# The first round of a two-layer transformer kernel: rows read on chip, separate semaphores for two stores, rows normalised by two engines, mean magnitudes in other banks

**Trace summary.** The page is one execution under the profiler, slowest core; times in us unless marked ns, Lnnn a source line. Parts: engine busy times, 40 slices in busy tenths (PEclk is TensorE's granted clock), DMA queues, the critical chain, the costliest instruction groups (busy, mean ns, idle before and its releaser), DMA issues.

```text
span 699.9 us, 13689 instructions
## 1 busy us (share of the span) xinstructions
PE 663.8 (95%) x4306; PEld 596.2 (85%) x4306; DVE 522.9 (75%) x1300; ACT 384.6 (55%) x845; POOL 191.4 (27%) x306
## 2 busy tenths in 40 slices
PE   6588899999999999999999999999999788999997
PEld 4477688989888988989898889889898777999996
DVE  5379967777877778776778777787767988676773
ACT  4285745683765477456837664774568573133222
POOL 2022312320331133023203311330233383142213
PEclk9889999999999999999999999999999999999999
DMA  8400100110011000100100110010034019656330
GB/s 295 171 1 31 31 20 1 32 50 0 3 34 41 0 15 22 42 0 30 49 0 4 33 42 0 15 34 0 0 95 94 2 51 206 105 181 106 55 69 16
DMA packets 40436, 34.57 MB, mean 49 GB/s; under 512 B 5042, under 2 KB 39122, under 8 KB 40274
## 3 DMA queue, kind: packets, MB, share of 16 engines
q1 hardware_dynamic: 40402, 34.15, 19.1%
HBM read 24.18 MB, written 9.96 MB: 49 GB/s over the span
## 4 chain that ended last, share of the span: by engine, by line
PE 80%; DVE 10%; ACT 4%; issue 3%; DMA 2%; POOL 1%; SPq 1%; DVEq 0%; ACTq 0%
PE gp L1509 10%; PE gp L1511 10%; PE gp L1510 10%; PE tp L1515 9%; PE sc L1565 4%; PE sc L1567 4%; PE sc L1564 4%; PE sc L1872 4%; PE gp L1515 3%; PE sc L1511 2%; PE sc L1510 2%; PE sc L1509 2%; PE sc L1628 2%; PE tp L1640 2%; PE tp L1509 2%
## 5 line engine op out<-in xcount | busy, mean ns | idle before, releaser
L726 POOL TENSOR_SCALAR prob<-prob,rinv 128x1024 f32<-128x1024 f32 (+7 forms) x128 | 96.6, 756 | 220.2 <-DVE rinv L1194 220.2
L898 ACT ACTIVATE prob<-sc,nmax 128x1024 f32<-128x1024 f32 (+7 forms) x128 | 95.4, 745 | 89.2 <-DVE nmax L1189 89.0
L1515 PE MATMUL tp<-ident,prob 128*128 128x128 f32 x576 | 86.1, 276 | 1.3 <-DVE pT1l L1202 0.6
L1515 PEld LDWEIGHTS tp<-ident,prob 128*128 128x128 f32 x576 | 67.8, 141 | 14.3 <-DVE pT1l L1202 7.1
L1189 DVE CUSTOM_DVE_ANT_1 sc<-sc,mask 128x1024 f32<-128x1024 f32 (+1 forms) x64 | 65.9, 1030 | 18.7 <-PE sc L1567 18.3
L1202 DVE TENSOR_TENSOR pT1l<-tp,pT1h 128x512 fp32r<-128x512 f32 (+3 forms) x128 | 69.3, 583 | 2.9 <-ACT pT1h L907 2.0
L907 ACT ACTIVATE pT1h<-tp 128x512 fp32r<-128x512 f32 (+3 forms) x128 | 59.4, 519 | 17.3 <-PE tp L1515 17.3
L1509 PE MATMUL gp<-pT1h,vh 128*128 128x512 f32 (+2 forms) x128 | 48.9, 382 | 0.0
L1511 PE MATMUL gp<-pT1h,vl 128*128 128x512 f32 (+2 forms) x128 | 46.0, 359 | 0.0
L1510 PE MATMUL gp<-pT1l,vh 128*128 128x512 f32 (+2 forms) x128 | 46.0, 359 | 0.0
L747 POOL TENSOR_TENSOR xrow<-xrow,half 128x1 f32<-128x1 f32 x8 | 4.4, 546 | 143.6 <-DVE xrow L1167 143.6
(11 more groups left out here) (537 smaller groups left out, 2063.2 us busy)
## 6 DMA issues: line engine op xcount, KB each, us to landing
qk_scratch<-stagh SPq DMA_DIRECT2D x16, 256.0 KB, 3.1
st_q<-qk_scratch SPq DMA_DIRECT2D x16, 192.0 KB, 4.9
st_k<-qk_scratch SPq DMA_DIRECT2D x16, 192.0 KB, 5.1
raw_k<-in_L_attn_W_K_dram SPq DMA_DIRECT2D x8, 256.0 KB, 2.8
raw_q<-in_L_attn_W_Q_dram SPq DMA_DIRECT2D x8, 256.0 KB, 2.7
raw_v<-in_L_attn_W_V_dram SPq DMA_DIRECT2D x8, 256.0 KB, 3.2
raw_q<-in_L_attn_W_O_dram SPq DMA_DIRECT2D x8, 256.0 KB, 2.5
qk_scratch<-stagl SPq DMA_DIRECT2D x8, 256.0 KB, 3.3
```

The lines of the kernel that those rows point to most:

```text
L726: nc.gpsimd.tensor_scalar(prob[s % 4][:, 0:w], prob[s % 4][:, 0:w], rinv[:, s % 4:s % 4 + 1], 1.0, ALU.mult, ALU.mult).then_inc(pn_done, 1)
L898: nc.scalar.activation(prob_view(prob[s % 4], TILE[s]), score_view(sc[s % 2], TILE[s]), ACT.Exp, scale=-1.0, bias=nmax[:, s % 4:s % 4 + 1] ...
L1515: last = nc.tensor.transpose(g[:, k * P:(k + 1) * P], b, idn)
```

**Starting point.**

| | before |
|---|---|
| time, median of 3 runs | 700.73 us (700.34 to 701.99) |
| time of the profiled execution | 701.67 us |
| its span | 699.9 us |
| TensorE (PE) busy | 663.8 us (95%) |
| VectorE (DVE) busy | 522.9 us (75%) |
| ScalarE (ACT) busy | 384.6 us (55%) |
| GpSimd (POOL) busy | 191.4 us (27%) |
| mean granted TensorE clock | 0.985 of full speed |

**Reference program.**

```python
x = L0_attn_x                                   # 1 x 1024 x 256, f32
xn = _layernorm(x, axis=-1)
x = x + _L0_attn_ref(xn, W_K, W_Q, W_V, W_O)      # 16 heads of 128, causal softmax
      + _L0_ffn_ref(xn, w_fc, w_proj)             # rows normalised, quantised to 8 bits; ternary weights
xn = _layernorm(x, axis=-1)
x = x + _L1_attn_ref(xn, ...)                     # ternary qkv_w and proj_w, chunks of 128
      + _L1_ffn_ref(xn, ...)                      # experts, top 8
...
def ternarize_weights(w):
    gamma = jnp.mean(jnp.abs(w))
    return jnp.sign(jnp.round(w / (gamma + EPS))) * gamma
```

**Modification.**

1. The first row tile of the feed-forward is read from `xn` on chip, after the first row tile's normalisation, instead of from the fetched `xq_tile`.
2. The stores have a semaphore each: `xn_out` for the rows, `raw1_out` for the raw matrices. The store of the rows is issued before two weight loads that it followed; step 3 waits for it alone, and step 7 for the other.
3. x comes in three pieces (2, 2 and 4 tiles) instead of four. Of each half of the rows ScalarE normalises two tiles and VectorE the other two; before, ScalarE took the first four and VectorE the last four. The transposes wait for two tiles of each; the warming matmuls are placed anew.
4. `GM` and `GN` go to the unused second banks of the score tiles, which are empty from step 4 on; `GN` moves from step 11 to step 7. Scores 8 and 9 wait until they have been read.

```diff
--- before.py
+++ after.py
@@ -350,12 +350,12 @@
 
         FFN_STEPS = {"K00": 3}
 
-        FIRST_BESIDE = {**BESIDE, 5: ["GM", "Q11"], 10: [("AV01", 6, 8), "U0"], 11: [("AV00", 0, 2), "GN"],
+        FIRST_BESIDE = {**BESIDE, 5: ["GM", "Q11"], 7: ["GN"], 10: [("AV01", 6, 8), "U0"],
                         12: ["U1", "FT", ("AV00", 2, 4)], 13: ["K01", "U2", "U3"], 14: ["Q01", "U4"],
                         15: ["Wv", ("AV11", 0, 2), "U5"], 16: ["F0", "F1", ("AV11", 2, 4), "U6"], 17: ["U7"]}
-        FIRST_TILES = ["V0", "Q10", "K10", "V1", "K11", "GM", "Q11", "V2", "Wo", "V3", "Wq", "Wk", "AV01", "U0", "GN", "U1", "FT",
+        FIRST_TILES = ["V0", "Q10", "K10", "V1", "K11", "GM", "Q11", "V2", "Wo", "GN", "V3", "Wq", "Wk", "AV01", "U0", "U1", "FT",
                        "AV00", "K01", "U2", "U3", "Q01", "U4", "Wv", "U5", "F0", "F1", "U6", "U7", "AV11"]
-        FIRST_TILE_BANKS = [0, 1, 0, 1, 0, 0, 1, 0, 1, 0, 0, 0, 1, 0, 1, 4, 1, 0, 4, 5, 1, 5, 1, 1, 4, 4, 5, 1, 1, 0]
+        FIRST_TILE_BANKS = [0, 1, 0, 1, 0, 8, 1, 0, 1, 9, 0, 0, 0, 1, 0, 4, 1, 0, 4, 5, 1, 5, 1, 1, 4, 4, 5, 1, 1, 0]
 
         TERN_STEPS = {6: (0, 0), 7: (0, 1), 8: (0, 2), 9: (0, 3), 10: (1, 0), 11: (1, 1), 12: (1, 2), 13: (1, 3)}
 
@@ -373,9 +373,11 @@
         ROUND = Order(NAMES, ACT_READS, DVE_READS, BANKS)
         LAST = Order(LAST_TILES + AFTER_LAST, ACT_READS, DVE_READS, LAST_TILE_BANKS + BANKS_LAST)
         banks4 = [gp[0], gp[1], tp[0], tp[1]]
-        banks8 = [t[:] for t in banks4] + [sc[0][:, 1, :], sc[1][:, 1, :], sc[0][:, 0, :], sc[1][:, 0, :]]
+        banks = [t[:] for t in banks4] + [sc[0][:, 1, :], sc[1][:, 1, :], sc[0][:, 0, :], sc[1][:, 0, :],
+                                        sc[0][:, 1, :], sc[1][:, 1, :]]
+        banks8 = banks[:8]
         start = Round(START, banks8, 0, 0, 0)
-        first_round = Round(FIRST, banks8, START.n, START.na, START.nd)
+        first_round = Round(FIRST, banks, START.n, START.na, START.nd)
         FORE = [a + b - c for a, b, c in ((START.n, FIRST.n, ROUND.n), (START.na, FIRST.na, ROUND.na),
                                           (START.nd, FIRST.nd, ROUND.nd))]
 
@@ -400,7 +402,8 @@
             TG.append(TG[-1] + (2 if i >= 4 else 1))
         NTG = TG[-1]
         LAG = 3
-        WARM = (10, 1, 2)
+        WARM = (10, 4, 1)
+        X_PARTS = [(0, 2), (2, 4), (4, 8)]
         FSTEPS = 11
 
         XSTEPS = 11
@@ -554,9 +557,8 @@
                 sp.wait_ge(tern1_done, t + 1)
                 sp.dma_start(tern_dram.ap()[:, bass.ds(t, 1), :], below1[:].rearrange("p (a d) -> p a d", a=1)).then_inc(tern1_out, 16)
 
-            for n_ in range(4):
-                sp.dma_start(acc[:, 2 * n_:2 * n_ + 2, :], x[0].rearrange("(t p) d -> p t d", p=P)[:, 2 * n_:2 * n_ + 2, :])\
-                  .then_inc(x_in[n_], 16)
+            for n_, (t0, t1) in enumerate(X_PARTS):
+                sp.dma_start(acc[:, t0:t1, :], x[0].rearrange("(t p) d -> p t d", p=P)[:, t0:t1, :]).then_inc(x_in[n_], 16)
             sp.dma_start(wraw["k"][:], w_k[0:2].rearrange("a h d -> h a d")).then_inc(k_in, 16)
             load_q(0)
             sp.dma_start(wraw["v"][:], w_v[0:2].rearrange("a h d -> h a d")).then_inc(v_in, 16)
@@ -565,20 +567,19 @@
             sp.dma_start(raw_pr[:], w_proj.rearrange("(t p) f -> p t f", p=P)).then_inc(pr_in, 16)
             sp.dma_start(raw_l1a[:], qkv_w.rearrange("(t p) d -> p t d", p=P)).then_inc(raws_in, 16)
             sp.dma_start(raw_l1b[:], proj_w.rearrange("(t p) d -> p t d", p=P)).then_inc(raws_in, 16)
+            sp.wait_ge(xn_act, NT // 2)
+            sp.wait_ge(xn_done, NT // 2)
+            sp.dma_start(xn_dram.ap(), xn[:]).then_inc(xn_out, 16)
             sp.wait_ge(g_ready, start.ready("Wq"))
             load_o(0)
             sp.wait_ge(g_ready, start.ready("Wv"))
             load_kv(1)
-
-            sp.wait_ge(xn_act, NT // 2)
-            sp.wait_ge(xn_done, NT // 2)
-            sp.dma_start(xn_dram.ap(), xn[:]).then_inc(spill, 16)
             sp.wait_ge(raws_in, 32)
-            sp.dma_start(raw1_dram.ap()[:, 0:6, :], raw_l1a[:]).then_inc(spill, 16)
-            sp.dma_start(raw1_dram.ap()[:, 6:8, :], raw_l1b[:]).then_inc(spill, 16)
-            sp.wait_ge(spill, 48)
-            load_xq(0)
+            sp.dma_start(raw1_dram.ap()[:, 0:6, :], raw_l1a[:]).then_inc(raw1_out, 16)
+            sp.dma_start(raw1_dram.ap()[:, 6:8, :], raw_l1b[:]).then_inc(raw1_out, 16)
+            sp.wait_ge(raw1_out, 32)
             load_raw1(0)
+            sp.wait_ge(xn_out, 16)
 
             def prefetch(u, r, more):
                 for name in WITH_TILES:
@@ -706,11 +707,10 @@
 
             for c in range(NCH):
                 tiles = slice(c * NT // NCH, (c + 1) * NT // NCH)
-                pool.wait_ge(xvar_done, c + 2)
+                pool.wait_ge(xvar_done, 2 * c + 2)
                 nc.gpsimd.tensor_tensor(rstd[:, tiles], rstd[:, tiles], half[:, tiles], ALU.pow).then_inc(const_pool, 1)
-                if c == 0:
-                    pool.wait_ge(const_pool, 2)
-                    nc.gpsimd.tensor_tensor(rows[:, 2, tiles], rows[:, 2, tiles], rstd[:, tiles], ALU.mult).then_inc(xbias_done, 1)
+                pool.wait_ge(const_pool, c + 2)
+                nc.gpsimd.tensor_tensor(rows[:, 2, tiles], rows[:, 2, tiles], rstd[:, tiles], ALU.mult).then_inc(xbias_done, 1)
 
             def l1_thresholds():
                 pool.wait_ge(scales_done, 2)
@@ -915,7 +915,9 @@
                     if s >= 1 and (r is not last_round or s < 2 * NT - 1):
                         high(finished(s - 1, r), r)
                     if s == LAG and r is first_round:
-                        act.wait_ge(spill, 48)
+                        act.wait_ge(xn_out, 16)
+                    if s == 4 + LAG and r is first_round:
+                        act.wait_ge(raw1_out, 32)
                     if s >= LAG:
                         high_p(u, s - LAG)
                     if s not in EXP_FIRST:
@@ -965,13 +967,14 @@
                     magnitude(5, raw_l1a[:, 4:6, :])
                     magnitude(6, raw_l1b[:])
 
-            act.wait_ge(xbias_done, 1)
-            for t in range(NT // 2):
-                nc.scalar.activation(xn[:, t, :], acc[:, t, :], ACT.Identity, scale=rstd[:, t:t + 1],
-                                     bias=rows[:, 2, t:t + 1]).then_inc(xn_act, 1)
-                if t == 1:
-                    high(["Wk"], start)
-            high([x_ for x_ in START.names if x_ != "Wk"], start)
+            for c in range(NCH):
+                act.wait_ge(xbias_done, c + 1)
+                for t in range(4 * c, 4 * c + 2):
+                    nc.scalar.activation(xn[:, t, :], acc[:, t, :], ACT.Identity, scale=rstd[:, t:t + 1],
+                                         bias=rows[:, 2, t:t + 1]).then_inc(xn_act, 1)
+                if c == 0:
+                    high(["Wk"] + XT[:2], start)
+            high([x_ for x_ in START.names if x_ not in ["Wk"] + XT[:2]], start)
 
             after_act = [x_ for x_ in AFTER if x_ in ROUND.read_by_act]
             heads(0, first_round)
@@ -1081,19 +1084,27 @@
                     link(nc.vector.bn_aggr(mv[:, t, :], stats[:, t, :]), False)
                 settle()
 
+            def centred(c):
+
+                dve.wait_ge(const_pool, c + 2)
+                for t in range(4 * c + 2, 4 * c + 4):
+                    nc.vector.tensor_scalar(xn[:, t, :], acc[:, t, :], mv[:, t, 0:1], rstd[:, t:t + 1],
+                                            ALU.subtract, ALU.mult).then_inc(xn_done, 1)
+
             for c in range(NCH):
                 tiles = range(c * NT // NCH, (c + 1) * NT // NCH)
                 for n_ in range(2):
-                    dve.wait_ge(x_in[2 * c + n_], 16)
+                    dve.wait_ge(x_in[n_ if c == 0 else 2], 16)
                     for t in tiles[2 * n_:2 * n_ + 2]:
                         link(nc.vector.bn_stats(stats[:, t, :], acc[:, t, :]), False)
+                    if c and n_ == 0:
+                        centred(0)
                 settle()
                 for t in tiles:
                     link(nc.vector.bn_aggr(mv[:, t, :], stats[:, t, :]), False)
                 settle()
                 of_half = slice(tiles[0], tiles[-1] + 1)
-                if c == 0:
-                    nc.vector.tensor_scalar(rows[:, 2, of_half], mv[:, of_half, 0], -1.0, None, ALU.mult).then_inc(xvar_done, 1)
+                nc.vector.tensor_scalar(rows[:, 2, of_half], mv[:, of_half, 0], -1.0, None, ALU.mult).then_inc(xvar_done, 1)
                 nc.vector.tensor_scalar(rstd[:, of_half], mv[:, of_half, 1], EPS_LN, None, ALU.add).then_inc(xvar_done, 1)
 
             def low(names, r):
@@ -1145,21 +1156,22 @@
                                                op1=ALU.subtract).then_inc(tern_done, 1)
 
             low(["Wk"], start)
-            dve.wait_ge(const_pool, 3)
-            for t in range(NT // 2, NT):
```

(37 more changed lines are left out.)

**Estimate beforehand.** In the first head pair nothing bounds the kernel but a wait for the fetched row tile. Gains of 8.0 + 1.5 + 0.5 + 0.3 = 10.3 us turn 700.7 into 690.4 us, range 687.5 to 693.8.

**After the run.** Change in run time: -1.4%.

| | before | after |
|---|---|---|
| time, median of 4 runs each | 701.36 us (700.34 to 702.09) | 691.30 us (690.53 to 692.35) |
| ratio | | 0.9859, 95% interval 0.9838 to 0.9879 |
| span of the profiled execution | 699.9 us | 688.8 us |
| TensorE waiting for VectorE's `vl` at the first kT1 projection | 8.0 us | 0 |

The kernel is 10.1 us faster by the medians. The spans of the two profiled executions lie 11.1 us apart, and this difference arises in the first round, as will be seen.

The account below looks back on a forecast made before the run.

Parts of the forecast that it names:

- The main cause: a pause of all engines: First head pair: VectorE waits for the fetched row tile before the score maxima, TensorE stands still; on-chip reading gains 8.0 us.
- What the pause was made of: First head pair: raw matrices' store lands, then the row tile is fetched back; on-chip reading takes store and fetch off the path.
- The clock behind the pause: The 10 us after the standstill: granted clock 0.70 becomes mostly full speed; ScalarE busy 8.60 us, so 1.5 of 3 us gained.
- The sums of magnitudes: Their 1.42 us wait for a bank goes with empty score banks; ScalarE and VectorE limit steps around it: 0.5 us gained.
- The start: Row normalisation on two engines: first half about 1 us earlier, second half later, clock 0.66 either way; 0.3 us net gain.
- The stores in time for step 3 and step 7: Stores sharing DMA engines with weight loads: rows' store lands before step 3 asks, raw matrices' store before step 7.
- The way to a slower kernel: Rows' store lands at 32.5 us, ScalarE and VectorE stand as long at step 3, start costs 2 us: 702.7 us; slower 0.01.
- The shift would reach the end: After the first round: TensorE is busy nearly throughout, so a shift of the first round should reach the kernel's end.

**Why the prediction was right.**

The prediction was 690.4 us, by 10.3 us of gain; measured were 691.3 us and 10.1 us. Its steps:

- **The main cause: a pause of all engines, 8.0 us.** The prediction said that in the first head pair VectorE waited for a row tile fetched back from DRAM, in front of the score maxima; that TensorE stood from 27.74 to 35.74 us for it; and that all of this would go. It did. With only the row read on chip, and nothing else of the change, the kernel took 691.24 us against 701.24 for the kernel before, which is the whole gain within the spread of the runs. In its trace the first kT1 projection follows the scores without a gap.
- **What the pause was made of.** The prediction named store and fetch together. With the fetch kept, a semaphore for each store and the rows' store issued 9.2 us earlier, the kernel took 694.48 us and TensorE still waited 1.9 us. So 6.1 us of the pause were the shared semaphore and the late store together, and 1.9 us were the trip through DRAM. In the trace of the kernel before, the rows' store had landed 3.9 us before the fetch was issued; for that time the fetch waited only for the 1 MB of raw matrices, which it does not read. Splitting the semaphore and issuing the store earlier cures most of the pause, reading on chip cures all of it, and doing both (with the rest of the change, 691.30 us) is worth no more than reading on chip alone (691.24 us).
- **The clock behind the pause, 1.5 us.** The prediction read a mean granted clock of 0.70 over the ten us behind the pause and took half of the 3 us. From the trace of the kernel before to that of the kernel with only the row read on chip, the stretch from the first score maximum to the end of the first round shrank by 9.5 us, the pause and 1.5 us more. But the kernel before with its pause filled with 36 matmuls kept the clock at 1.00 behind the pause and was only 0.5 us faster by the median (ratio 0.9992, 0.9978 to 1.0006). Its profiled run lost the clock again at 48 us; it was the slowest of ten, and the others have no trace. That the pause costs clock is shown; what this is worth is between 0 and 1.5 us.
- **The sums of magnitudes, 0.5 us.** The prediction expected most of the 1.42 us wait to come back elsewhere. With only this part undone, the stretch from the first score maximum to the end of the first round took 53.7 us against 53.0 in the changed kernel's first profile, and 54.4 in its second, which lost the clock. The times were 692.72 us against 690.96 in runs side by side, with overlapping intervals of the ratios, and 0.95 us of the distance of these two profiles lay in front of the first score maximum, where this part does not act. So the medians have the predicted sign, and the size is open. The move took away 2.4 us of waits, the prediction having counted only the first bank's, and 1.5 us of it turned at once into other waits of TensorE for VectorE.
- **The start, 0.3 us: the rows came as predicted, the clock did not.** The prediction held that the first half of the rows would come about 1 us earlier and the second half later, and that the clock would be at 0.66 from 10 to 15 us either way. The granted clock was 1.00 there after the change, and the first scores came 1.33 us earlier (19.75 against 21.08 us). That is more than the start's own work. The old start, in the run of the kernel with only the row read on chip, was granted 1.00 too, and against it the new start has the first half's transposes 1.31 us earlier (9.32 against 10.63 us), the second half's 0.23 us later (12.22 against 11.99 us), and the first maximum 0.37 us earlier. The other 0.96 us are the clock's: by as much the kernel with only the row read on chip, whose start is the old one, had its first maximum ahead of the kernel before. The old start lost the clock in four of five profiles and the new one in none of three. But the three profiles of the new start put the first maximum at 21.50, 21.66 and 22.61 us, so that 0.37 us is within the spread. By the medians, the changed kernel with its old start (691.37 us) is as fast as with the new one (691.30 us), so that the missed clock did not show in the sum.
- **The stores in time for step 3 and step 7.** The prediction expected the rows' store to land before step 3 asked for it. It was issued at 12.19 us and took 8.0 us, so it landed at 20.2 us, and step 3 came after 29 us. The raw matrices' stores had landed by 25.0 us, well before step 7. No wait of ScalarE or VectorE for a store appears. The way to a slower kernel, a new wait of the same length at step 3, was therefore 9 us away. With one semaphore for all three stores, and the row on chip, they had landed by 28.79 us, VectorE's step 3 began at 29.39 and ScalarE's at 30.72: no wait either, but 0.6 us from one.
- **The shift would reach the end.** TensorE is busy nearly all the time behind the first round (299.8 of the 300 us from 200 to 500 us), and every kernel of this study took 427.6 to 427.8 us from the first to the last of GpSimd's `below` (a comparison made once in each round), whatever had happened before. In the profiles the changed kernel was 11.5 us ahead at the first, 11.7 us at the last and 11.1 us at the end; the end behind the last `below` took 186.0 to 187.2 us from kernel to kernel, with the clock.

The forecast agrees with the medians to 0.9 us in the time and to 0.2 us in the gain. That is luck in part: single runs of one kernel lie up to 3.5 us apart, the term for the clock may be anything from 0 to 1.5 us, and reading the row on chip alone gained 10.0 us, so that the 0.8 us forecast for the magnitudes and the start cannot be told from nothing in the sum.

**What to carry to other kernels.**

Where every engine idles at the same time, look at what the last releaser waited for by semaphore but not by data: here the fetch waited 3.9 us for a counter shared with two unrelated stores, and the store that it does need was issued 9.2 us later than in the kernel that issued it first. Such a pause could here be taken at its full length into the forecast since the engine that sets the end is busy almost without gaps behind it, and one small cure of the wait (a copy that is still on chip) left the other cures without effect. Time is best shared out by marks in the trace, such as one instruction per round, and terms under 1 us are to be held against the run-to-run spread before a cause is given to them.

**What the runs showed of the hardware.**

TensorE's granted clock fell to 0.50, 1.2 GHz instead of 2.4, behind short waits too, and not in every run. A wait of 1.5 us in front of the sums of magnitudes cost it in the kernel with the filled pause (0.50 from 48 to 50 us), but not in the one with the row on chip alone (1.00 from 38 to 40 us); a wait of 2.0 us at 50.7 us cost it in one profile of the changed kernel and not in the other. With that fall the maximum of step 9 came at 54.37 us and not at 52.76, and 0.15 us of this lag was there before it: about 1.5 us for one fall. The Trainium skill, page "TensorE: Matmul & The Clock Gate", section "Part 1: The HAM clock gate", says that the matmul at which the clock rises after a start differs between runs of the same kernel. The profiles show the like for a fall, with 0.66 and 1.00 for the same start from 10 to 15 us. A trace of one run of each kernel therefore carries 1 to 2 us of chance, and the start seemed to be worth no more than that.

The same fetch of 128 KB took 2.6 us to land when it was issued after the stores had landed, and 5.6 us when it was issued right behind two weight loads of 256 KB and ahead of 1 MB of stores. The 1 MB store of the rows took 5.1 us when issued at 20.89 us, right behind two weight loads, and 8.0 us when issued at 12.19 us, while the raw matrices were still being loaded (until 17.7 us). The Trainium skill, page "DMA: Bandwidth & Descriptors", section "Two DMAs through the same engine are not ordered", says that only the completion semaphore orders a read behind the write that it depends on. In these kernels the fetch was always issued behind that semaphore, so no run here shows what happens without it.
